# Layer-0 experts as straight code, with weights loaded by halves and their low parts made on VectorE

**Profiler page.** The page is one execution under the profiler, slowest core; times in us unless marked ns, Lnnn a source line. Parts: engine busy times, 40 slices in busy tenths (PEclk is TensorE's granted clock), DMA queues, the critical chain, the costliest instruction groups (busy, mean ns, idle before and its releaser), DMA issues.

```text
span 1447.2 us, 21881 instructions
## 1 busy us (share of the span) xinstructions
PE 1274.8 (88%) x6017; PEld 1019.2 (70%) x6018; DVE 666.5 (46%) x1186; ACT 562.8 (39%) x1029; POOL 823.7 (57%) x589
## 2 busy tenths in 40 slices
PE   3998279998988989577999999999899999999893
PEld 1444257787777767347998998887778878788782
DVE  4999668888888884262112113122131221312220
ACT  6654433434343444352223224334343333433441
POOL 6986546676767765134335534646665465564562
PEclk9999589999999999787999999999999999999996
DMA  7453434545546564853213422534445253352432
GB/s 241 161 178 121 162 82 103 170 110 178 148 135 189 174 176 124 242 208 120 83 62 105 115 87 83 142 111 126 123 143 135 88 146 118 109 153 87 110 102 36
DMA packets 67897, 191.26 MB, mean 132 GB/s; under 512 B 10928, under 2 KB 19120, under 8 KB 57520
## 3 DMA queue, kind: packets, MB, share of 16 engines
q1 hardware_dynamic: 47600, 143.86, 29.1%
q0 software_dynamic: 17920, 42.28, 15.1%
q10 hardware_dynamic: 2304, 4.20, 0.8%
HBM read 253.34 MB, written 47.06 MB: 208 GB/s over the span
## 4 chain that ended last, share of the span: by engine, by line
PE 55%; DMA 11%; POOL 11%; issue 11%; DVE 6%; ACT 3%; DVEq 2%; ACTq 1%; SPq 1%; POOLq 0%
PE bank L1216 21%; PE bank L1286 20%; PE bank L1135 9%; DMA out<-yo,idx 5%; DMA rgu<-gu 4%; PE bank L1012 3%; DMA out<-yb,idx 2%; POOL wcl L696 2%; POOL A_ek L545 1%; POOL A_e L551 1%; POOL A_ekv L548 1%; POOL wdn L645 1%; PE bank L1137 1%; POOL A_t L561 1%; DMA eu_d<-A_e 1%
## 5 line engine op out<-in xcount | busy, mean ns | idle before, releaser
L696 POOL TENSOR_TENSOR wcl<-wrw,wch 128x1024 fp32r<-128x1024 f32 x128 | 321.0, 2519 | 317.4 <-ACT wch L936 317.2
L1745 DVE SCALAR_TENSOR_TENSOR htl<-bank,hth 128x512 fp32r<-128x512 f32 (+1 forms) x256 | 130.8, 552 | 514.7 <-ACT hth L969 514.7
L969 ACT ACTIVATE hth<-bank 128x512 fp32r<-128x512 f32 (+1 forms) x256 | 111.7, 489 | 440.3 <-PE bank L1216 431.4
L1216 PE MATMUL bank<-XTh,wch 128*128 128x384 f32 (+2 forms) x640 | 227.3, 355 | 15.8 <-POOL wcl L696 9.8
L1216 PE MATMUL bank<-XTh,wcl 128*128 128x384 f32 (+2 forms) x640 | 223.9, 350 | 0.0
L1216 PE MATMUL bank<-XTl,wch 128*128 128x384 f32 (+2 forms) x640 | 223.3, 349 | 0.0
L1286 PE MATMUL bank<-wch,hth 128*128 128x512 f32 x500 | 197.2, 394 | 7.4 <-DVE bank L1767 4.4
L1286 PE MATMUL bank<-wch,htl 128*128 128x512 f32 x500 | 196.1, 392 | 0.0
L1286 PE MATMUL bank<-wcl,hth 128*128 128x512 f32 x500 | 196.0, 392 | 0.0
L1135 PE MATMUL bank<-wgu,xth 128*128 x592 | 172.5, 414 | 16.5 <-issue 8.7
L1216 PEld LDWEIGHTS bank<-XTh,wch 128*128 128x128 f32 x640 | 121.9, 190 | 35.4 <-issue 21.4
(11 more groups left out here) (243 smaller groups left out, 2039.3 us busy)
## 6 DMA issues: line engine op xcount, KB each, us to landing
rgu<-gu SPq DMA_DIRECT2D x42, 2048.0 KB
wrw<-wc SPq DMA_DIRECT2D x64, 1024.0 KB, 4.8
rdn<-dn SPq DMA_DIRECT2D x41, 1024.0 KB
A_kT<-fs_t SPq DMA_DIRECT2D x16, 256.0 KB, 3.4
sgT<-x_t SPq DMA_DIRECT2D x4, 1024.0 KB, 7.1
ek_d<-A_ek SPq DMA_DIRECT2D x16, 256.0 KB, 2.6
eu_d<-A_e SPq DMA_DIRECT2D x16, 256.0 KB, 2.9
hbuf<-h_rows SPq DMA_DIRECT2D x4, 1024.0 KB, 9.8
```

What stands on the lines that cost most here:

```text
L696: g.tensor_tensor(half_of(wcl, p), half_of(wrw, p), half_of(wch, p).bitcast(F32), ALU.subtract)\
L969: s.activation(hth[p][:, c:c + n], banks[h][:, 0:n], ACT.Relu).then_inc(f_hh, 1)
L1216: last = m.matmul(bank_[:, 0:n], w1c(w, wp)[:, k, sub * P:(sub + 1) * P], a[:, xp, k, c:c + n], start=(k == 0 and i == 0), stop=(k == KD - ...
L1745: v.scalar_tensor_tensor(htl[p][:, c:c + n], banks[h][:, 0:n], 0.0, hth[p][:, c:c + n].bitcast(F32), ALU.max, ALU.subtract).then_inc(f_hl, 1)
```

**Starting point.**

- time, median of 3 runs: 1456.89 us (1453.55 to 1456.95)
- the profiled execution: its own time: 1449.12 us
- its span: 1447.2 us
- mean granted TensorE clock: 0.945
- TensorE matmul busy: 1274.8 us (88%)
- VectorE busy: 666.5 us (46%)
- ScalarE busy: 562.8 us (39%)
- GpSimd busy: 823.7 us (57%)

**Computes.**

```python
# cond, both layers: kf and vf are the side input, decay comes from w and time_emb
ek = exp(min(kf, 30)); ekv = ek * vf; euk = exp(min(u + kf, 30))
nf, df = scan(a * decay + (ekv, ek))               # forward over T
nb, db = scan(a * decay + (ekv, ek), reverse=True)  # backward over T
num = nf + nb - ekv + euk * vf
den = df + db - ek + euk
out = sigmoid(x) * num / max(den, 1e-8) * (0.8 + 0.2 * tf)

# layer-0 experts, two per token, weights w
hh = einsum('nd,edf->nef', xf, gate_up)             # 512 -> 2 x 512
act = gelu(gate) * up
y = einsum('nef,efd->ned', act, down)               # 512 -> 512
out = einsum('ne,ned->nd', combine * per_expert_scale, y)

# layer-1 experts, two per token, 640 rows at most per expert
h = relu(dispatched @ w1); expert_out = h @ w2      # 512 -> 2048 -> 512
```

**Patch.** Stage D is written out for 39 tiles instead of loops over 40. The gate/up load, its high part and the wait on its low part are each in two halves with semaphores of their own. The low part of the output weights is made on VectorE in one operation. The product ekv is stored by the first stage and loaded with the chunk, instead of being made in stage D; the chunk's sum of numerators moves from VectorE to GpSimd; the scans of the denominator go behind the tile's low part; the ratio is stored by the sync engine's queue instead of ScalarE's. Three row buffers replace two. TensorE's conditional around a tile's matmuls is kept for the first seven tiles only. In stage F, eight hidden blocks instead of four are put off, the low parts of the last four w2 chunks go to VectorE, and there are more buffers for them.

```diff
-XRD = 2
+XRD = 3
+NGD = NG - 1
+LATE = 8
 # first stage: ekv is stored, and its buffer waits for the store
+                sp.wait_ge(s_ekv, q + 1)
+                sp.dma_start(ekv_d[q], cA["ekv"][:, p, :]).then_inc(s_kvo[p], 16)
+                static_wait(pl, s_kvo[p], 16 * (q // 2))
...
 # stage D, loads
-                static_wait(sp, d_lgu, t - 1)
-                sp.dma_start(rgu[p][:, :, :].rearrange("p k f -> p (k f)"), ..., cond=c).then_inc(d_rgu[p], 16)
+                static_wait(sp, d_lgu, 2 * t - 2)
+                for h in range(2):
+                    sp.dma_start(rgu[p][:, HALVES[h], :]..., cond=c).then_inc(d_rgu[p][h], 16)
...
 # GpSimd
-            def lo_dn(t, p):
-                    for k in range(KD):
-                        g.tensor_tensor(place_of(wdn, n + 1)[:, k, :], rdn[p][:, k, :],
-                                        place_of(wdn, n)[:, k, :].bitcast(F32), ALU.subtract)
+                        g.tensor_tensor(cD["num"][:, :], cD["nf"][:, :], cD["e21"][:, :], ALU.add).then_inc(c_num, 1)
...
 # ScalarE, tile t
+                act.wait_ge(d_gu, t + 1)
+                s.activation(ga[:, :], GP[:, :], ACT.Gelu).then_inc(d_gelu, 1)
-                    hi_gu(t + 2, p, i + 2)
+                    hi_gu(t + 2, p, i + 2, 0)
+                    store_y(t - 1, 1 - p)
+                act.wait_ge(d_ta, t + 1)
+                s.activation(ath[p][:, :, :], quad(TA), ACT.Copy).then_inc(d_ah, 1)
+                    hi_gu(t + 2, p, i + 2, 1)
+                    hi_dn(t + 1, 1 - p, i + 1 + p)
...
 # TensorE, tile t
+                pe.wait_ge(d_lgu, 2 * t + 1)
+                    for o, a, w, start, stop in terms[:half]: ...
+                    pe.wait_ge(d_lgu, 2 * t + 2)
+                    for o, a, w, start, stop in terms[half:-2]: ...
+            def some_rows(t):
+                if t >= NGD - 2 * S // P:
+                    return nullcontext()
+                return pe.If(pe.value_load(vali[0:1, bass.ds(t, 1)], min_val=0, max_val=1))
...
 # VectorE, tile t
+                    lo_x(t + 1, 1 - p)
+                v.scalar_tensor_tensor(ga[:, :], ga[:, :], wd[:, p:p + 1], UP[:, :], ALU.mult, ALU.mult)\
+                    lo_gu(t + 1, 1 - p, 1)
+                if p == 0 and fin:
+                    bound(i - 2)
+                    inverse(i - 2)
+                if p == 1 and fin:
+                    ratio1(i - 2)
+                if p == 1 and cond:
+                    scans_num(i - 1)
-                        scans_den(i - 1)
+                v.tensor_tensor(atl[p][:, :, :], quad(TA), ath[p][:, :, :].bitcast(F32), ALU.subtract)\
-                        num(i - 1)
+                    lo_dn(t + 1, 1 - p)
+                    lo_gu(t + 2, p, 0)
+                if p == 1 and cond:
+                    scans_den(i - 1)
+                    terms(i - 1)
+            def lo_dn(t, p):
+                c = dve.value_load(chgi[0:1, bass.ds(t, 1)], min_val=0, max_val=1)
+                dve.wait_ge(d_hdn, t + 1)
+                static_wait(dve, d_ldn, t)
+                v.tensor_copy(tick[0:1, 7:8], tick[0:1, 0:1])
+                with dve.If(c):
+                    n = dve.value_load(wplace[0:1, bass.ds(t, 1)], min_val=0, max_val=2)
+                    v.tensor_tensor(place_of(wdn, n + 1)[:, :, :], rdn[p][:, :, :],
+                                    place_of(wdn, n)[:, :, :].bitcast(F32), ALU.subtract)
+                v.tensor_copy(tick[0:1, 8:9], tick[0:1, 0:1]).then_inc(d_ldn, 1)
-                v.tensor_tensor(cD["df"][:, :], cD["ek"][:, :], cD["kT"][:, :], ALU.mult).then_inc(c_ekv, 1)
...
 # stage F, the end on TensorE
+                pe.wait_ge(f_wl2v, 2)
+                pe.wait_ge(f_hl, 2 * (F_LATE + 3))
+                rows(0, 0, 0, 3)
+                pe.wait_ge(f_wl2v, LATE // 2)
+                pe.wait_ge(f_hl, 8 * NGRP)
-            for q in range(1, 4):
+            for q in range(1, LATE):
                 hidden_last(q, *now)
```

More of the change, by code:

```diff
@@ L1 @@
-from contextlib import ExitStack
+from contextlib import ExitStack, nullcontext
 import numpy as np
@@ L43 @@
 NCH = 2 * NGRP
+LATE = 8
+F_LATE = 4 * NGRP - LATE
+C_LATE = NCH - LATE // 2
 TURNS = ((0, 1), (2, 3), (4,), ())
@@ L47 @@
 NZ = 3
-XRD = 2
+XRD = 3
+NGD = NG - 1
 E30 = float(np.exp(np.float64(30.0)))
 CLIP = 30.0
-assert NG * P == ROWS and 2 * S // P + E - 1 <= NG
+assert NG * P == ROWS and 2 * S // P + E - 1 <= NGD
 ROUTE_A, ROUTE_B = NT // 2 + 3, NT // 2 + 5
@@ L182, in adaln_moe_kernel @@
         wdn = at(64, "wdn", [P, 4, KD, D], F32R)
+        HK = KD // 2
+        HALVES = (slice(0, HK), slice(HK, KD))
         def place_of(w, n):
@@ L222, in adaln_moe_kernel @@
         wcl = [at(kb, f"wcl{i}", [P, 2048], F32R) for i, kb in enumerate((56, 176))]
+        wch += [at(104 + 4 * i, f"w2h{i}", [P, 1024], F32R) for i in range(2)]
+        wcl += [at(168 + 4 * i, f"w2l{i}", [P, 1024], F32R) for i in range(2)]
         def w1c(w, p):
@@ L227, in w2c, with w2_place @@
         def w2c(w, p):
-            return w[p][:, KD * HC:].rearrange("p (s d) -> p s d", s=2)
+            half = w[p][:, KD * HC:] if p < 2 else w[p][:, :]
+            return half.rearrange("p (s d) -> p s d", s=2)
+        def w2_place(c):
+            return c % 2 if c < NCH - 2 else 2 + c % 2
         bank = [ctx.enter_context(nc.psum_tensor(f"bank{i}", [P, 512], F32)) for i in range(8)]
@@ L277, in adaln_moe_kernel @@
         s_eko = [sem(f"ek_stored{i}") for i in range(2)]
+        s_kvo = [sem(f"ekv_stored{i}") for i in range(2)]
         s_euo = [sem(f"eu_stored{i}") for i in range(2)]
@@ L435, in _, with store_ratio, load_chunk @@
             load_dn(2, 0)
[L437 to L452, removed]
+            def store_ratio(q):
+                sp.wait_ge(c_rt, q + 1)
+                sp.dma_start(ratio_d[q], rtb).then_inc(c_out, 16)
+            def load_chunk(q):
+                sp.wait_ge(c_num, q)
+                sp.wait_ge(c_dm, q)
+                for n, src in (("kT", fs_t), ("ek", ek_d), ("df", ekv_d), ("e21", eu_d)):
+                    sp.dma_start(cD[n][:, :], src[q]).then_inc(c_in, 16)
+            for t in range(NGD):
+                i, p = divmod(t, 2)
+                if p == 0 and 0 <= i - 3 < NQ:
+                    store_ratio(i - 3)
+                if p == 0 and 1 <= i - 1 < NQ:
+                    load_chunk(i - 1)
+                if t + 4 < NGD:
+                    load_gu(t + 4, p)
+                if t + 3 < NGD:
+                    load_dn(t + 3, 1 - p)
             for p in range(2):
-                sp.wait_ge(d_rgu[p], 16 * (NG // 2 + 1))
-                sp.wait_ge(d_rdn[p], 16 * (NG // 2 + 1 - p))
+                for h in range(2):
+                    sp.wait_ge(d_rgu[p][h], 16 * ((NGD + 1 - p) // 2))
+                sp.wait_ge(d_rdn[p], 16 * ((NGD + 1 - p) // 2))
             sp.wait_ge(s_xo, 16 * B)
@@ L491, in _ @@
             store_cw(1)
-            with sp.Fori(0, NGRP - 1) as G:
+            with sp.Fori(0, NGRP - 2) as G:
                 for p in range(2):
                     load_w(2 * G + 2 + p, 2 * G + 2 + p, p)
+            for p in range(2):
+                sp.wait_ge(f_wl1, C_LATE + p + 1)
+                sp.wait_ge(f_wl2v, p + 1)
+                sp.dma_start(wrw[p][:, :], wc[NCH - 2 + p]).then_inc(f_w[p], 16)
             for p in range(2):
@@ L625, in scatter_d @@
                                      bounds_check=HROWS - 1, oob_is_err=True, compute_op=ALU.add).then_inc(d_yo, 16)
-            for t in range(XRD + 1):
+            for t in range(XRD):
                 gather_d(t)
@@ L649, in stage_d @@
[L649 to L673, removed]
+            for t in range(NGD):
+                i, p = divmod(t, 2)
+                cond = 1 <= i <= NQ
+                if p == 0:
+                    if t + 3 < NGD:
+                        gather_d(t + 3)
+                    if t + 4 < NGD:
+                        gather_d(t + 4)
+                    if t >= 1:
+                        scatter_d(t - 1)
+                else:
+                    if cond:
+                        pl.wait_ge(c_nb, i)
+                        g.tensor_tensor(cD["nf"][:, :], cD["nf"][:, :], cD["nb"][:, :], ALU.add).then_inc(c_s1, 1)
+                    scatter_d(t - 1)
+                    if cond:
+                        pl.wait_ge(c_db, i)
+                        g.tensor_tensor(cD["df"][:, :], cD["df"][:, :], cD["db"][:, :], ALU.add).then_inc(c_s2, 1)
+                        pl.wait_ge(c_dd, i)
+                        pl.wait_ge(c_s2, i)
+                        g.tensor_tensor(cD["df"][:, :], cD["df"][:, :], cD["dd"][:, :], ALU.add).then_inc(c_den, 1)
+                    if cond:
+                        g.tensor_tensor(cD["e21"][:, :], cD["dd"][:, :], cD["kT"][:, :], ALU.mult).then_inc(c_dv, 1)
+                        pl.wait_ge(c_dv, i)
+                        pl.wait_ge(c_s1, i)
+                        static_wait(pl, c_rat, i - 1)
```

(156 more changed lines are left out.)

187 lines of the change are left out of this document (79 added, 108 removed).

**Forecast.** The prediction took TensorE to bound the layer-0 experts between expert changes. Gains of near 20, 3, 2 and 4 us, less losses of perhaps 5 and some 3 us, sum to about 21 us: 1436 us, between 1412 and 1456.

**After the run.** Run time went down by 1.0%.

| | before | after |
|---|---|---|
| time, median | 1455.22 us (4 runs, 1449.83 to 1456.95) | 1435.3 us (4 runs, 1433.99 to 1437.57) |
| the profiled execution: its own time | 1449.12 us | 1434.64 us |
| its span | 1447.2 us | 1432.4 us |

The ratio is 0.9896, with a 95% interval from 0.9867 to 0.9925; of 1455.22 us that is a gain of 11 to 19 us, where the medians differ by 19.9 us. The profiled execution of before is none of its four timed runs and was faster than all of them, so the two traces differ by 14.8 us.

The account below looks back on a forecast made before the run.

Parts of the forecast that it names:

- Halved loads and copies at an expert change: Layer-0 experts: halving the gate/up load and ScalarE's copy saves about 3 us at each of seven changes, near 20 us.
- Low parts of the output weights on VectorE: Layer-0 experts: VectorE's single operation is shorter than GpSimd's slices, three on the chain with 3.77 us; 3 us gained.
- Straight code and one empty tile less: Layer-0 experts' tiles: dropping branches that are mostly hidden, and one empty tile, gains 2 us.
- The end of layer 1's experts: Deferring eight hidden blocks fills TensorE's 2.10 us wait and starts serial row additions earlier: 4 us, less extra turns.
- First stage, a loss of 5 us: First stage: the extra store of the products and its wait on GpSimd cost perhaps 5 us.
- VectorE standing behind ScalarE at a change: At an expert change in the layer-0 experts: VectorE standing behind ScalarE takes back some 3 us.

**Why the prediction came out.**

The forecast was 1436 us and 1435.3 us was measured, but that was luck: the sum came out by other terms than it was made of. The measured gain has three parts in the traces, 6 us ahead of the first tile with rows, 6 us in the tiles and 3 us at the hand-over to layer 1, against 20 us forecast at expert changes. Of these three parts a run shows the first by itself, the one empty tile less: with it put back the kernel took 1445.1 us, 7 to 10 us more. In the tiles, those without a change of expert gained about 17 us (two of them went from 19.63 to 18.68 us), by matmuls that follow each other faster and by idle time that is gone, and the changes took about 11 us of that back.

- **Halved loads and copies at an expert change, forecast at 3 us for each of seven changes, near 20 us: this step failed.** At the first three changes the tile took 15.4 to 15.5 us before and 16.1 to 17.1 us after. With both half copies moved back ahead of the activation's copy the time was the same (1436.45 us). The forecast took ScalarE's 3.63 us copy for what ends last, but VectorE ended last already in the kernel before: at the first change TensorE waited 1.79 us for VectorE's product with the gelu and 1.42 us for the weights' low parts from VectorE. The 8.05 us over which the matmuls behind that change were spread hold no wait at all; they ran at a granted clock of 0.50 (1.2 GHz) at first. In the changed kernel the scans for a chunk of layer 1's recurrence and the weights' low parts stand ahead of the product with the gelu, and TensorE's waits for VectorE rose from 21.3 to 30.3 us. With the scans of layer 1's recurrence cut from 512 to 8 columns the tiles at a change fell to between 11.0 and 13.9 us, and layer 1's experts began 19 us earlier.
- **Low parts of the output weights on VectorE, counted at 3 us: the direction was right, the size could not be read from one row.** With that one step back on GpSimd, all else as in the changed kernel, the time is 1470.4 us, 35 us more. Not the operation's length is what counts but the place of an engine in order: GpSimd's four slices (7.05 us at one change) held its gathers and TensorE's output product, which then waited up to 6.75 us. In the kernel before TensorE waited only once, for 1.8 us, ahead of a product for these low parts; that the step costs so much more now may come from the rest of the change, which gave GpSimd the sum of numerators and made the denominators come later, but no run shows it.
- **Straight code and one empty tile less, 2 us together: mis-sized.** With the empty tile back the time rose to 1445.1 us, by 7 to 10 us, and the first tile with rows came 7.6 us later; an empty tile has no matmuls to speak of, but the next one still comes 6 to 7 us behind it (5.98 us in the kernel before, 6.67 us with the tile put back). With TensorE's loop and conditionals back the kernel took 1443.4 us, 8 us more, and with the conditionals alone 1442.44 us; for these two the intervals of the ratios overlap with that of the changed kernel. The idle time without a named wait ahead of the matmuls had been 8.7 us and is 0.4 us. The forecast took the branches for mostly hidden.
- **The end of layer 1's experts, 4 us: missed.** That stage took 784.8 us before and 784.9 us after. The 2.10 us gap at the end was filled, but the last hidden blocks run one behind the other without output products between them, and TensorE's waits for GpSimd's low parts rose from 9.8 to 14.0 us in the stage. The serial additions to the output rows at the end, which were to start earlier, started 752.8 us into the stage instead of 753.5 us.
- **First stage, a loss of 5 us: missed, to the good.** With the extra store, it ended 0.4 us later.
- **VectorE standing behind ScalarE at a change, a loss of 3 us: a loss on VectorE came, but it was larger and not by this wait.** TensorE's waits for VectorE rose by 9 us, while VectorE's waits for ScalarE's copy of the activation fell from 23.9 to 6.9 us. VectorE was late by its own order and by the chunk's load, with the product ekv that is now loaded: among the layer-0 experts it waited 22.9 us in 11 places for that load, the longest, 4.4 us, at an expert change.

About 6 us of the gain have a place but no cause: six matmuls follow in 1.37 us instead of 1.40 us. They did in all six variants of the changed kernel, with TensorE's loop and conditionals back too, so the straight code is not the reason. The buffers' places in memory and the other engines' traffic differ from before; neither was tried alone. The 3 us at the hand-over to layer 1 have no shown cause either: from the last gelu to the first matmul of layer 1's experts the variants took 73.3 to 78.1 us, the kernel before 76.8 us and the changed one 73.9 us. The stored ekv, the sum on GpSimd, the third row buffer and the ratio's store were not run alone.

**What to carry to other kernels.**

Before counting a wait as saved, ask which engine ends next behind it: here TensorE's waits at an expert change were for VectorE before the change too, and halving ScalarE's copy ahead of it gave nothing. An operation moved between in-order engines is priced by what stands behind it in either order, not by its length. An empty iteration of a pipeline across four engines costs time even without work (the first tile with rows came 7.6 us later for one), so the number of iterations is worth a look first.

**What the hardware showed unexpectedly.**

- GpSimd's addition of two 128x512 tiles, 1.28 us at 512.31 us, took 3.44 us when VectorE's subtraction of two tiles began 0.04 us after it (275.67 us and 275.71 us in the timeline above), that is, about the subtraction's 2.27 us plus its own. The Trainium skill's "SBUF — State Buffer", section "SBUF: two separate sides", says that GpSimd and VectorE share a port pair as an exclusive lock, taken also by a VectorE operation with two inputs in SBUF, and that the loser waits for the whole instruction. This trace agrees in the length, with 3.44 us against 2.27 + 1.28 us, though by its records GpSimd's addition began first. It makes VectorE's 2048-column operations a cost for GpSimd as well. The other way round, VectorE's subtraction took 2.83 us (268.68 us) when it began while such an addition of GpSimd's was running (268.10 to 269.37 us).
- At the returns of TensorE's loop of six tiles the engine idled 0.9 to 1.9 us ahead of the next matmuls. The Trainium skill's "Runtime: NRT & Kernel Launch", section "Instruction fetch mechanics", says that a taken branch out of the fetched window forces a fetch before execution goes on. The idle times at the returns agree with it; that a fetch is what filled them no run here shows. Gaps of 0.6 to 1.25 us stood ahead of tiles inside the loop's body too, so a return is not the only source.
